# A rewritten prologue, weight work moved into the first groups, and 20 identity products ahead of the first turn of x

## The diff under test

The prologue now loads the mask second and ctx right behind wq and wk, projects k ahead of q into separate banks of the score and FFN PSUM (`x_bank`), copies each stacked row set once for the whole group from two queues, and normalises group 1 ahead of the scores. The FFN weights' loads come later, and their preparation moves into the steps of groups 0 and 1. The reciprocal of the 1024-wide scale row gives way to eight reciprocals per partition that TensorE spreads over a row; the sums over a single column give way to products with the first column of the identity. TensorE starts with 20 products of the identity with itself. In all groups, `XStats` and `XRstd` of the group two ahead stand earlier in the third block and `SqLow` 1 later in the fourth.

```diff
-        (0, "Out", 0), (0, "OutSum", 0),
+        (0, "Out", 0), (0, "OutSum", 0), (2, "XStats"),
         (-1, "Up", 0),
-        (0, "Shift", 2), (0, "MaxRow", 2), (0, "ShiftLoad", 2), (-1, "Relu", 0), (-1, "Square", 0),
+        (0, "Shift", 2), (0, "MaxRow", 2), (0, "ShiftLoad", 2), (-1, "Relu", 0), (-1, "Square", 0), (2, "XRstd"),
         (1, "XProj", 3), (1, "Bias", 3), (1, "StackK", 0), (-1, "SqLow", 0),
-        (0, "Mix", 1, 0), (0, "Mix", 1, 1), (0, "Evict", 1), (2, "XStats"), (2, "XRstd"),
+        (0, "Mix", 1, 0), (0, "Mix", 1, 1), (0, "Evict", 1),
         (-1, "Up", 1), (-1, "Relu", 1), (-1, "Square", 1),
     ]
     block3 = [
-        (-1, "SqLow", 1),
         (0, "S1", 3),
         (0, "Turn4", 1),
         (0, "Max", 3, 0), (0, "Norm4", 1),
         (-1, "Up", 2), (-1, "Relu", 2), (-1, "Square", 2),
         (1, "XVal", 0),
-        (0, "Turn2", 1), (0, "AttnHigh", 1), (0, "Max", 3, 1), (0, "AttnLow", 1),
+        (0, "Turn2", 1), (0, "AttnHigh", 1), (0, "Max", 3, 1), (0, "AttnLow", 1), (-1, "SqLow", 1),
...
-    if not before:
-        block0 += [(0, "Ternary", 0)]
-        block1 += [(0, "OverHalf", 2), (0, "LowWeights", 0)]
-        block2 += [(0, "OverHalf", 3), (0, "LowWeights", 1), (0, "Ternary", 1)]
-        block3 += [(0, "LowWeights", 2)]
+    if before == 0:
+        block0 = [
+            (0, "S1", 0),
+            (0, "Max", 0, 0), (0, "XVal", 0), (0, "ValSum", 0), (0, "Max", 0, 1), (0, "XVal", 1), (0, "ValSum", 1),
+            (0, "Shift", 0), (0, "MaxRow", 0), (0, "ShiftLoad", 0),
+            (0, "XVal", 2), (0, "ValSum", 2),
+            (1, "XTurn", 0), (1, "XTHigh", 0), (1, "XTLow", 0), (1, "XTurn", 1), (1, "XTHigh", 1), (1, "XTLow", 1),
+            (0, "ResBias", 0), (2, "XLoad"),
+        ]
+        block1[5:5] = [(0, "Sums", 0)]
+        block1 += [(0, "RowScale"), (0, "Signs", 0), (0, "OverHalf", 0), (0, "OverHalf", 1)]
+        block2 += [(0, "Ternary", 0), (0, "Sums", 1), (0, "Scales"), (0, "Signs", 1)]
+        block3[2:2] = [(0, "Sums", 2)]
+        block3 += [(0, "LowWeights", 0), (0, "LowWeights", 1), (0, "OverHalf", 2), (0, "OverHalf", 3)]
+    if before == 1:
+        block0 = [(-1, "Ternary", 1)] + block0 + [(-1, "LowWeights", 2)]
+        block1 += [(-1, "LowWeights", 3)]
     return [step for block in (block0, block1, block2, block3) for step in block if -before <= step[0] <= after]
...
-    return [(0, "XStats"), (0, "XRstd"), (0, "XNorm"), (0, "Weights", 0), *turns, (0, "CtxHigh"), (0, "CtxLow"),
-            (1, "XLoad"), (1, "CLoad"), (0, "Load", 0),
-            *project[0], (0, "Absolute"), (0, "Sums", 0), *project[1], (0, "RowScale"), *project[2], (0, "Inverse", 0),
-            *project[3], (0, "StackQ", 0), (0, "StackK", 0), (0, "Inverse", 1),
-            (0, "Weights", 1), (0, "Sums", 1), (0, "Inverse", 2), (0, "Scales"), (0, "Signs", 0),
-            (0, "Signs", 1), *values, (0, "Inverse", 3), (1, "XStats"), (1, "XRstd"), (0, "OverHalf", 0),
-            (0, "OverHalf", 1), (1, "XNorm")]
+    return [(0, "XStats"), (0, "XRstd"), (0, "Mask"), (0, "XNorm"), (0, "Weights", 0), (0, "CtxHigh"), (0, "CtxLow"),
+            (0, "XTurn", 0), (0, "XTurn", 1), (0, "XTHigh", 0), (0, "XTHigh", 1), (0, "XTLow", 0), (0, "XTLow", 1),
+            (1, "XLoad"), (0, "FirstMask"), (0, "FcLoads"), (0, "Gates"),
+            (0, "XProj", 2), (0, "Bias", 2), (0, "XProj", 3), (0, "Bias", 3), (0, "FirstStack", 1),
+            (0, "XProj", 0), (0, "FirstBias", 0), (0, "XProj", 1), (0, "FirstBias", 1), (0, "FirstStack", 0),
+            (1, "XStats"), (1, "XRstd"), (1, "XNorm"), (0, "Weights", 1),
+            (1, "CLoad"), (0, "Load", 0), (0, "LowLoads"), (0, "Absolute")]
 
 
...
             return bank_x[:, 0:D] if bank == "x" else bank_f[:, b % 2, 0:D]
 
+        mask_row = kept[0:GROUPS, 0:2, :].rearrange("p b n -> p (b n)")
+        def x_bank(g, n):
+
+            if not first_group(g):
+                return bank_x[:, :]
...
                 stack(g, half, 1, k_stack, k_stacked)
 
+            def first_mask(g):
+                sp.wait_ge(mask_written, 16)
...
+                sp.dma_start(k_stack[ROW_MASK:P:QUAD, :, :], scratch_mask[0:1, :].unsqueeze(1).to_broadcast([4, 4, TOK])
+                             ).then_inc(k_stacked[0], 16)
+
+            def first_stack(g, which):
+
+                tile, done = ((q_stack, q_stacked), (k_stack, k_stacked))[which]
+                sp.wait_ge(qk_biased, DC if which == 1 else 2 * DC)
+                for i in range(P // DEPTH // 2):
+                    base, slot = QUAD * (i // 2), DC * (i % 2)
+                    sp.dma_start(tile[base:base + DEPTH, slot:slot + DC, :],
...
 
             sp.dma_start(x_in[:, :, :], x[0:SG].rearrange("b p d -> p b d")).then_inc(x_loaded, 16)
+            sp.dma_start(mask_in[:, :], mask.rearrange("(g s) k -> g (s k)", s=SG)).then_inc(mask_loaded, 16)
             load_weights(0)
...
-            sp.dma_start(mask_in[:, :], mask.rearrange("(g s) k -> g (s k)", s=SG)).then_inc(small_loaded, 16)
-            sp.dma_start(c_in[:, :, :], ctx_t[:, 0:TOK].rearrange("(c p) t -> p c t", p=P)).then_inc(c_loaded, 16)
             load_weights(1)
-            sp.dma_start(fc_in[:, :, :], w_fc_t.rearrange("(c p) n -> p c n", p=P)).then_inc(fc_loaded, 16)
-            sp.dma_start(pj_in[:, :, :], w_proj_t.rearrange("(c p) n -> p c n", p=P)).then_inc(fc_loaded, 16)
-            sp.dma_start(v_in[:, :], v).then_inc(low_loaded, 16)
-            sp.dma_start(fb_in[:, :], fast_b_t).then_inc(low_loaded, 16)
-            sp.dma_start(u_in[:, :], u_t8).then_inc(low_loaded, 16)
             sp.wait_ge(mask_made, 1)
-            sp.dma_start(scratch_mask, mask_row[:, :]).then_inc(mask_written, 16)
-
...
                     pe.wait_ge(consts_made, 1)
+                    pe.wait_ge(qk_biased, 2 * DC)
                     for n in range(2):
                         mm = split_product(bank_f[:, n, :], [(ones[:, :], fc_abs[:, c, n * 512:(n + 1) * 512]) for c in range(DC)])
                     mm.then_inc(sums_made, 1)
                     return
+                if step == 2:
+
+                    pe.wait_ge(inverse_made, 1)
+                    for u in range(HC):
+                        mm = pe.matmul(bank_f[:, u // 4, (u % 4) * P:(u % 4 + 1) * P], fc_inverse[:, u:u + 1].to_broadcast([P, P]),
+                                       ident[:, :], start=True, stop=True)
+                    mm.then_inc(sums_made, 1)
+                    return
                 pe.wait_ge(abs_made, 2)
-                split_product(bank_mix[:, 0:D], [(ones[:, :], pj_abs[:, c, :]) for c in range(HC)])
+                pe.wait_ge(row_scaled, 1)
+                split_product(bank_f[:, 0, 0:D], [(ones[:, :], pj_abs[:, c, :]) for c in range(HC)])
                 for u in range(HC):
-                    split_product(bank_mix[:, D + u:D + u + 1],
-                                  [(fc_abs[:, c, u * P:(u + 1) * P], ones[:, 0:1]) for c in range(DC)])
+                    pe.matmul(bank_f[:, 0, D + u:D + u + 1], scale_row[:, u * P:(u + 1) * P], ident[:, 0:1], start=True, stop=True)
 
                 pe.wait_ge(low_loaded, 16 * LOW_LOADS)
                 for c in range(DC):
-                    mm = pe.matmul(bank_mix[:, FV_COL + c * RANK:FV_COL + (c + 1) * RANK], v_in[:, c * P:(c + 1) * P],
+                    mm = pe.matmul(bank_f[:, 0, FV_COL + c * RANK:FV_COL + (c + 1) * RANK], v_in[:, c * P:(c + 1) * P],
                                    fb_in[:, :], start=True, stop=True)
...
                 pe.wait_ge(x_normed, SG * g + 2 * half + 2)
                 if half == 0:
                     need(pe, vals_made, SG * (g - 1) + 3)
-                else:
+                elif not first_group(g):
                     pe.wait_ge(xt_lo_made, 2 * g + 1)
                 for c in range(DC):
                     for n in range(2):
-                        mm = pe.transpose(bank_x[:, (2 * c + n) * P:(2 * c + n + 1) * P],
+                        mm = pe.transpose(x_bank(g, half)[:, (2 * c + n) * P:(2 * c + n + 1) * P],
                                           x_in[:, 2 * half + n, c * P:(c + 1) * P], ident[:, :])
...
                 hi, lo = (xt_hi, xt_lo) if which == 0 else (ct_hi, ct_lo)
+                pe.wait_ge(w_split, 1)
                 if m == 0:
                     pe.wait_ge(xt_lo_made, 2 * g + 2)
                     need(pe, vals_made, SG * g)
-                    need(pe, w_split, 1)
-                else:
+                elif not first_group(g):
                     pe.wait_ge(qk_biased, 2 * DC * g + m)
                 if m == DC:
                     pe.wait_ge(ct_hi_made, g + 1)
-                    pe.wait_ge(ct_lo_made, g + 1)
                 cols = slice(c * P, (c + 1) * P)
-                split_product(bank_x[:, :], [(w[:, which, k, cols], t[:, k, :])
-                                             for w, t in ((w_hi, hi), (w_lo, hi), (w_hi, lo)) for k in range(DC)]
```

(146 more changed lines are left out.)

20 lines of the change are left out of this document (10 added, 10 removed).

## What the kernel has to compute

```python
q = split_heads(layernorm(x) @ Wq + bq); k = split_heads(ctx @ Wk + bk); v = split_heads(ctx @ Wv + bv)
attn = softmax(where(mask, q @ k.T / sqrt(16), -inf))
x = x + tanh(g_xattn) * (merge_heads(attn @ v) @ Wo + bo)

def bitlinear(x, w):                                   # w_fc: 1024x256, w_proj: 256x1024
    scale = clip(mean(abs(w), axis=1, keepdims=True), 1e-5, None)
    return x @ (clip(round(w / scale), -1, 1) * scale).T

n = layernorm(x)
r = relu(bitlinear(n, w_fc) + gate * (n @ v.T @ fast_b.T @ u.T))
x = x + tanh(g_ffn) * bitlinear(r * r, w_proj)
```

## The kernel as it stood

| what | value |
|---|---|
| median of three runs | 520.35 us |
| profiled execution, its own time | 519.18 us |
| span of that execution | 517.4 us |
| TensorE matmul busy | 441.6 us (85%) |
| VectorE busy | 302.4 us (58%) |
| ScalarE busy | 253.7 us (49%) |
| GpSimd busy | 184.9 us (36%) |
| mean granted TensorE clock | 0.941 |

### Its profile

One profiled execution on the slowest core, in us unless ns is written; L12 is line 12 of the kernel. 1 busy time (PEld: TensorE's weight loads), 2 busy tenths in 40 slices (PEclk: granted clock), 3 DMA queues, 4 the chain that ended last, 5 costly groups with the idle time before them and its releaser, 6 DMA issues.

```text
span 517.4 us, 13127 instructions
## 1 busy us (share of the span) xinstructions
PE 441.6 (85%) x4968; PEld 362.2 (70%) x4968; DVE 302.4 (58%) x621; ACT 253.7 (49%) x409; POOL 184.9 (36%) x205
## 2 busy tenths in 40 slices
PE   1687188667989998899899989999899999979986
PEld 0366066555767976798688868887688778857885
DVE  4065756664677545855586555655775466555544
ACT  2450033235565365735573556446653674368624
POOL 5101423412153423433342434333444143236444
PEclk9995569779999998999999997999899999999999
DMA  6810013101410241015101510042102210210001
GB/s 209 280 31 13 1 43 120 49 2 43 124 24 23 63 140 30 23 34 156 36 29 30 155 37 26 15 114 77 23 27 60 60 36 22 58 44 2 22 22 41
DMA packets 32430, 30.31 MB, mean 59 GB/s; under 512 B 6368, under 2 KB 29944, under 8 KB 32384
## 3 DMA queue, kind: packets, MB, share of 16 engines
q1 hardware_dynamic: 32384, 29.69, 20.2%
HBM read 16.80 MB, written 4.21 MB: 41 GB/s over the span
## 4 chain that ended last, share of the span: by engine, by line
PE 52%; issue 20%; DVE 11%; POOL 8%; ACT 4%; SPq 2%; DMA 1%; POOLq 0%; DVEq 0%; ACTq 0%
PE bank_x L534 7%; PE bank_f L708 7%; PE bank_score L631 6%; PE bank_f L735 4%; PE bank_mix L647 4%; PE bank_mix L534 4%; PE bank_f L736 4%; POOL square L1079 4%; PE bank_score L609 4%; DVE maxima L965 4%; ACT relu L840 2%; PE bank_f L711 2%; PE bank_mix L654 2%; PE bank_x L566 1%; PE bank_mix L660 1%
## 5 line engine op out<-in xcount | busy, mean ns | idle before, releaser
L1079 POOL TENSOR_TENSOR square<-relu 128x512 f32<-128x512 f32 (+1 forms) x72 | 72.6, 1009 | 90.1 <-ACT relu L840 87.9
L965 DVE TENSOR_REDUCE maxima<-bank_score 128x8 f32<-128x1024 f32 x64 | 77.8, 1218 | 32.8 <-PE bank_score L609 32.8
L1022 DVE TENSOR_TENSOR sq_lo<-square,sq_hi 128x512 fp32r<-128x512 f32 (+1 forms) x72 | 48.5, 678 | 51.1 <-POOL square L1079 51.0
L799 ACT ACTIVATE probs<-bank_score 128x1024 f32<-128x1024 f32 x64 | 62.0, 1022 | 21.9 <-PE bank_score L631 21.5
L840 ACT ACTIVATE relu<-bank_f,fc_scale 128x512 f32<-128x512 f32 (+1 forms) x72 | 45.4, 631 | 36.2 <-PE bank_f L711 36.1
L1085 POOL TENSOR_TENSOR kept<-y,kept 128x256 f32<-128x256 f32 x32 | 23.7, 741 | 89.7 <-DVE y L1028 89.6
L735 PE MATMUL bank_f<-pj_tern,sq_hi 128*128 128x256 f32 x200 | 50.6, 291 | 0.0
L736 PE MATMUL bank_f<-pj_tern,sq_lo 128*128 128x256 f32 x200 | 48.6, 281 | 0.0
L708 PE MATMUL bank_f<-nt_hi,fc_tern 128*128 128x512 f32 (+1 forms) x144 | 47.6, 413 | 0.0
L631 PE MATMUL bank_score<-q_stack,k_stack 18*128 18x128 f32 x1024 | 41.1, 301 | 3.4 <-DVE maxima L965 1.8
L631 PEld LDWEIGHTS bank_score<-q_stack,k_stack 18*128 18x128 f32 x1024 | 34.9, 203 | 12.6 <-issue 8.7
(11 more groups left out here) (132 smaller groups left out, 896.0 us busy)
## 6 DMA issues: line engine op xcount, KB each, us to landing
x_in<-in_x SPq DMA_DIRECT2D x8, 512.0 KB, 3.9
c_in<-in_ctx_t SPq DMA_DIRECT2D x8, 512.0 KB, 4.7
res<-in_x SPq DMA_DIRECT2D x16, 256.0 KB, 2.8
q_stack<-qk SPq DMA_DIRECT2D x128, 32.0 KB, 2.0
k_stack<-qk SPq DMA_DIRECT2D x128, 32.0 KB
out_x<-kept SPq DMA_DIRECT2D x16, 256.0 KB, 3.0
q_stack<-max_rows SPq DMA_DIRECT2D x128, 2.0 KB
fc_in<-in_w_fc_t SPq DMA_DIRECT2D x1, 1024.0 KB, 8.1
```

What stands on the lines that cost most here:

```text
L799: act.activation(probs[:, 8 * t:8 * (t + 1), :].rearrange("p h t -> p (h t)"), bank_score[:, 2 * t:2 * t + 2, :].rearrange("p r n -> p (r ...
L965: dve.tensor_reduce(maxima[:, b, 0:HEADS].rearrange("p (j r) -> p r j", r=QUARTERS)[:, 2 * t:2 * t + 2, :], bank_score[:, 2 * t:2 * t + 2, ...
L1022: dve.tensor_tensor(sq_lo[:, u, cols], square[:, u % 2, cols], sq_hi[:, u, cols].bitcast(F32), ALU.subtract).then_inc(sq_lo_made, 1)
L1079: pool.tensor_tensor(square[:, u % 2, cols], relu[:, u % 2, cols], relu[:, u % 2, cols], ALU.mult).then_inc(square_made, 1)
```

## Expected

The prediction took TensorE to bound the kernel once the groups overlap, with long idle stretches in the head; 20 + 7 + 2 - 9 gave a 20 us gain, so 500 us, range 489 to 510.

## On the chip

Change in run time: -6.3%.

The changed kernel took 488.34 us (median of four runs, 485.29 to 495.12), the kernel before 519.97 us in the same session. The ratio is 0.9374, with a 95% interval of 0.9319 to 0.943; it leaves out the run of 495.12 us, a slow one at a granted clock of 0.931 against 0.940 to 0.947 in the other three. The profiled execution took 488.53 us, with a span of 486.7 us against 517.4.

The account below looks back on a forecast made before the run.

Parts of the forecast that it names:

- nothing or a little for the reordered steady state: All groups' repeated steps: the changed order, with the ternary weights in group 1, was charged no time or a little.
- near 25 us, 20 us earlier: Head: first score products start near 25 us in place of 45.28 us, a gain of 20 us.
- the 5 us put down for bias and copies: Head, between projections and first scores: bias plus eight small copies on two queues take 5 us more.
- The 7 us for the gap behind the first scores: Behind the first scores: VectorE work leaves the place where TensorE stands 12.45 us, gaining 7 us.
- The 9 us given back to the moved weight work: Group 0: sums, new turn of the inverse, signs and comparisons now lie inside it, charged 9 us.
- The 2 us for a warmer clock: Stretch behind the first scores, clock at 0.50 before: less idling should spare perhaps 2 us.

## Looking back

### Why the prediction was wrong

The forecast was 500 us, with a range of 489 to 510; the kernel took 488.34 us. The direction was right and the size too small: 31.6 us of gain where 20 were forecast. The main cause of the outcome is one step's place in VectorE's list. `SqLow` 1 splits the square of an FFN tile, which GpSimd makes, into its high and low part. With this step of the steady state moved behind `AttnLow` 1 and nothing else changed, the old kernel took 499.91 us against 520.79 beside it, ratio 0.9618. The new prologue and first groups with the old steady order took 508.0 us (501.25 to 513.01), ratio 0.9812.

In the traces the head gives less than was forecast and the steady state much more. At the first FFN tile the changed kernel leads by 13.7 us, where I had 20 us; the next five periods add 19.4 us; 2.4 us are lost again behind them. That makes the 30.7 us between the two spans.

**The step that failed: "nothing or a little for the reordered steady state".** I took the reordering for a small cost and all of the 20 us from the head. It was worth about 20 us of gain by itself. In each of these periods of the kernel before, VectorE stood 2.42 to 2.51 us at the split that needed GpSimd's square; GpSimd had just computed the reciprocal root for a group two ahead, 1.02 us, and only then did the square. Behind the split in VectorE's list stood the maximum and the normalisation of the attention, and TensorE waited 2.04 to 2.32 us for the normalised tile. The trace before had the sign: the total of TensorE's waits had 23.7 us for this tile, the largest entry, against 12.4 us for the wait in the head that I did use. I never asked which wait ended last in a steady period, because TensorE looked busy on the page of the profile. The Trainium skill's Perfetto Trace Analysis (Tensor Engine Instruction) says of the other engines that "ACT/DVE/GPSIMD are strict FIFO"; this trace agrees, the maximum going 2.6 us after its scores were done (198.48 against about 195.9).

**A wait can cost more than itself.** Behind the 2.04 us wait at 200.37 us the granted clock was 0.72 over the next 6 us, and pairs of products took 1.05 us in place of 0.63, so part of it ran at 1.2 in place of 2.4 GHz. The five periods took 53.0 to 56.1 us, against 50.2 to 50.6 without the wait. The waits for the tile, with a second one of about 1 us in two of the periods, make 13.0 of the 19.4 us; nearly all of the rest lies in the three periods in which the clock fell. The two others kept the clock at 1.00 behind waits of the same length, 2.04 and 2.31 us, and cost 2.9 and 2.5 us, about as much as their waits (2.97 and 2.31 us). Why the clock fell behind some of these waits and not behind others stays open. When only the statistics of the group two ahead were moved, the wait shrank to 0.82 us, the clock stayed at 1.00 in all five periods and they took 51.3 to 51.7 us, about 1.1 us more than without the wait; that kernel took 506.08 us. The Trainium skill's TensorE: Matmul & The Clock Gate (HAM oscillation — how this bites in real kernels) describes a loop in which TensorE waits for a DMA ahead of every tile and drops to the lower clock each time. This trace agrees that a wait repeated in a loop can bring the lower clock back, but here it followed three of the five waits.

**The first scores "near 25 us, 20 us earlier": too early by 5 us.** They started at 30.27 us. The projections were done by 18.9 us, as forecast, but the 5 us put down for bias and copies left no room for slow copies; over the whole kernel before, copies of q (32 KB each) land in 2.0 us. In the new prologue the 2 MB load of the FFN weights, issued from 14.57 us on, was in flight, and the copies (64 KB each) landed in 8.1 us on one queue and 8.3 us on the other. With that load issued behind them they landed in 2.5 and 2.7 us and the scores started at 23.16 us. That kernel took 479.95 us, but how much of the 8.4 us is due to the load is not shown, as it ran in another session than the changed kernel and the intervals of the two ratios overlap. The Trainium skill's DMA: Bandwidth & Descriptors (Queues, rings and completion order) says that the two issuing queues use the same DMA engines, which take turns between them; the nearly equal landing times fit the shared engines, and the taking of turns is not shown by any run here.

**The 7 us for the gap behind the first scores: the right size, in part by luck.** TensorE stood 12.45 us there, and I counted 7 us of it as gained. The lead grew from 15.0 us at the first scores to 22.9 at the second, 7.9 us. The wait itself shrank by 11.8 us, to 0.61; some 4 us went to two sets of value products that moved into the gap and that the forecast did not name.

**The 9 us given back to the moved weight work: right as a net.** The lead fell from 22.9 to 13.7 us at the first FFN tile, so 9.2 us were given back to the sums (4.91 and 3.72 us among them) and the rest of the moved work. The parts were not separated, and the same stretch took from 72.0 to 75.4 us in the four kernels with the old prologue, so the agreement is no closer than that.

**The 2 us for a warmer clock: not there.** I had hoped that less idling would keep the clock up. TensorE stood 11.39 us for the copies, the clock was 0.65 and then 0.50, and the first two sets of scores took 2.09 us each, as before the change. The 20 products come ahead of that wait. Without them the scores start at 30.54 us, practically the same, and the kernel took 481.93 us (ratio 0.9273, 0.9196 to 0.935), so they show no gain.

### What to carry to other kernels

When engines take their steps in list order, look in one steady period for the wait that ends last on the bounding engine and follow it back through each list: a step that can wait should not stand ahead of one whose inputs are ready and whose result the bounding engine needs next. A reordering of a repeated body is priced per period and times the number of periods; here that was the larger part of the gain. A small copy that the first products wait for should be issued ahead of bulk loads, whatever queue it is on.

### What was not expected of the hardware

Waits of the same length, at the same place in the loop, were followed by different clocks: one of 2.04 us by a granted clock of 0.72 over 6 us, another of 2.04 us and one of 2.31 us by 1.00. Waits of 0.82 us in that place left it at 1.00 in all five periods. A copy of 64 KB took 8.1 us on one queue and 8.3 us on the other from issue to landing beside a 2 MB load, and 2.5 and 2.7 us with that load issued behind it.
